# x + h and the output bias on VectorE in pieces of 256 columns where 512 stood

## The chip, the cores and the metric

One NeuronCore of a Trainium2 chip runs the whole program in one launch. The metric is the device time of an execution in microseconds (us), as the median of several; a profile shows one execution in more detail.

## The reference

The program is one layer of a graph network over N = 50,000 nodes of 128 features and E = 25,000 edges of 32 features, all in float32:

```
h   = relu(layernorm(x))
m   = relu(relu([h[src], h[dst], edge] @ Wm1 + bm1) @ Wm2 + bm2)      # one row per edge
agg = segment_sum(m, dst)                                             # one row per node
out = x + h + relu([h, agg] @ Wu1 + bu1) @ Wu2 + bu2
```

The change touches x + h + bu2, the part of the last line that needs nothing of the edges.

## The kernel before

The program has two parts. The first walks over nodes and edges at once in STEPS = 49 iterations: an iteration has 1024 nodes (two groups of 512 columns once transposed) and 512 edges, that is eight tiles of 128 rows of x gathered by edge end. The second part, not touched here, walks over 98 groups of 512 nodes, sums the messages of each group by matrix products with one-hot tiles, and writes the output. What the first part leaves for it lies in two scratch tensors in HBM: hu_scratch (h @ Wu1 of the node, with its bias) and xh_scratch (x + h + bu2, 512 KB for each iteration).

Each engine has an order of its own, written out by hand, and engines meet only at semaphores. Iterations overlap: while VectorE is in body s, it works on the statistics of nodes s and of edge ends s-1, and finishes x + h of nodes s-1.

VectorE (vector_1), body s, in this order: the small instructions of the statistics (L467 opens them), with eight bn_stats of the next nodes strewn between them (L446); a wait for ScalarE's square root (L595 there, L481 is the first instruction after it); more small instructions, and between them the two x + h (L506, from zn and xn into xh_o, one for each half h); rstd (L493) runs after the first of them and shift (L497) after the second; then the two additions of b_out to xh_o in place (L512); the normalisation of the eight gathered tiles (L520); from body 4 on a one-hot tile and the low part of one tile of messages for early sums (L529, L532), every fourth time an addition from PSUM (L538); and bn_stats over the next eight gathered tiles (L455), which wait for the gathers. Body 48 has its x + h and b_out after L520, body 49 has them at its very end.

TensorE (tensor_1) takes in body s the edge products of iteration s-2 (L735 to L741), the products of nodes s-1 with w_uh (L729), m2 (L745), the transposes of the gathered tiles that L520 has normalised (L713), the message product (L762), the two products of the early sums (L752, L754) and the transposes of nodes s (L722). ScalarE (scalar_1) opens a body with the issue of loads of nodes and edges and with the square root (L595); then follow copies out of PSUM (L619, L623), the node normalisation (L600, in two halves, with the two stores of iteration s-2 issued between them), relu copies of the transposed ends (L607), messages (L638) and relu copies of the transposed nodes (L614), the last of the body.

GpSimd (gpsimd_1) does little but gather: one indirect DMA for each tile (L369), eight for an iteration, into a ring of four iterations. It may be four iterations ahead of the transposes of the ends, and has at most three gathers in its queue.

Of the kernel before, what the change touches and what calls it, by code (L numbers as in the profile page):

```python
# [11 lines left out]
ALU = mybir.AluOpType  # L12
# [4 lines left out]
N, E, D, DE = 50000, 25000, 128, 32  # L17
# [42 lines left out]
def build(nc, x, ends, dst_rows, dst_cols, edge_t, wm1, bm1, wm2, bm2, wu1, bu1, wu2, bu2, out):  # L60
    with ExitStack() as ctx:
        def sb(name, shape, dt=F32, on=ctx):
            return on.enter_context(nc.sbuf_tensor(name, shape, dt))
# [4 lines left out]
        def sem(name):  # L68
            return ctx.enter_context(nc.semaphore(name))
# [13 lines left out]
        b_out = sb("b_out", [P, W])  # L83
# [11 lines left out]
        xh_o = sb("xh_o", [P, 2, 2, W])  # L95
# [17 lines left out]
        s_xs, s_xh = sem("x_and_h_summed"), sem("xh_ready")  # L113
# [95 lines left out]
        with ExitStack() as one:  # L209

            xg = sb("xg", [P, 4, 8, D], on=one)
            xn = sb("xn", [P, 4, 8, D], on=one)
            zn = sb("zn", [P, 2, 8, D], on=one)
# [219 lines left out]
            def vector_1(dve, tiles):  # L433
# [68 lines left out]
                def x_plus_h(s, slot, h):  # L502

                    half = slot % 2

                    dve.tensor_tensor(xh_o[:, half, h, :].rearrange("p (j d) -> p j d", j=4),  # L506
                                      zn[:, half, 4 * h:4 * h + 4, :], xn[:, slot, 4 * h:4 * h + 4, :], ALU.add
                                      ).then_inc(s_xs, 1)

                def add_b_out(s, slot, h):  # L510
                    dve.wait_ge(s_xs, 2 * s + h + 1)
                    dve.tensor_tensor(xh_o[:, slot % 2, h, :], xh_o[:, slot % 2, h, :], b_out[:], ALU.add  # L512
                                      ).then_inc(s_xh, 1)

                def normalise(s, slot):

# [23 lines left out]
                def body(s, slot, use):  # L540
# [11 lines left out]
                    def between(i):  # L552
                        if i < 8 and below(s, STEPS - 1):
                            stat_of_nodes(s + 1, after, i)
                        if i == 8 and at_least(s, 1):
                            dve.wait_ge(s_za, 2 * s)
                            if at_least(s, 3):
                                dve.wait_ge(s_sto[prev % 2], 64 * use + 32 * ((slot - 1) // 2))
                        if i in (8, 9) and at_least(s, 1):
                            x_plus_h(s - 1, prev, i - 8)  # L560
                        if i >= 10 and at_least(s, 1):
                            if not at_least(s, 2):
                                dve.wait_ge(s_w, 16 * 11)
                            add_b_out(s - 1, prev, i - 10)
# [533 lines left out]
```

## Time and profile before

| | |
|---|---|
| three executions | 776.51, 777.58, 777.83 us (median 777.58) |
| the profiled execution, its own time | 777.03 us |
| its span, first to last instruction | 775.3 us |
| granted TensorE clock, mean | 0.996 |
| busy share PE, DVE, ACT, POOL | 89%, 88%, 80%, 70% |
| x + h (L506), 98 instructions | 67.4 us, mean 689 ns |
| b_out (L512), 98 instructions | 62.9 us, mean 681 ns |
| gathers (L369), 392 instructions | 394.0 us, mean 1005 ns |

PE is TensorE, DVE VectorE, ACT ScalarE, POOL GpSimd. A busy share is an average over the whole span; the chain of waits follows the work that ended last back to what released it, and a timeline shows start and duration of each instruction. An instruction can start before the one ahead of it on its engine has ended: the duration that is shown is from its own start to its own end. The first part ends at about 530 us of the span.

### The profile page before, as it was taken

The page shows a single profiled execution, that of the slowest core. Times are in us where ns is not written, and L with a number is a line of the kernel's source. Part 1 is how long each engine was busy: PE and PEld are TensorE (multiplying, and loading weights), DVE is VectorE, ACT ScalarE, POOL GpSimd, SP SyncE. Part 2 cuts the span into 40 slices and gives each one's busy share as a digit, 9 for nine tenths or more (in the row PEclk, how much of TensorE's full clock was granted, in tenths as well). Part 3 has the DMA queues.
Part 4 walks back from the last instruction along what each step waited for, and adds up shares of the span by engine and source line. Part 5 has one row for each costly group of instructions (what it writes and reads, how often), then busy time and mean ns, then how long its engine had stood idle before and what let it go on. Part 6 is the DMA issues. An engine that isn't in the chain of part 4 may idle for free.

```text
span 775.3 us, 18396 instructions
## 1 busy us (share of the span) xinstructions
PE 690.5 (89%) x3154; PEld 419.1 (54%) x3155; DVE 685.0 (88%) x2348; ACT 623.9 (80%) x1434; POOL 541.6 (70%) x740
## 2 busy tenths in 40 slices
PE   0498999898999999999998899998999999999997
PEld 0244444454444444444444454445778887777675
DVE  3778999999999999999989899885999999988886
ACT  0577888888888888888888788887878888888885
POOL 7777777777777777777777777763676666555452
PEclk9999999999999999999999999999999999999999
DMA  5455666767666666656676667555879999999998
GB/s 149 127 183 201 235 234 207 238 220 242 216 224 208 230 220 230 231 203 233 219 247 216 206 210 247 194 181 199 250 235 301 336 341 348 353 351 350 357 359 286
DMA packets 102924, 190.34 MB, mean 246 GB/s; under 512 B 15481, under 2 KB 16892, under 8 KB 102896
## 3 DMA queue, kind: packets, MB, share of 16 engines
q1 hardware_dynamic: 49824, 87.46, 33.2%
q10 hardware_dynamic: 40528, 76.89, 27.2%
q0 software_dynamic: 12544, 25.72, 12.3%
q14 instruction: 22, 0.18, 0.1%
q8 instruction: 6, 0.10, 0.1%
HBM read 110.13 MB, written 79.87 MB: 245 GB/s over the span
## 4 chain that ended last, share of the span: by engine, by line
PE 30%; DMA 27%; issue 16%; DVE 10%; ACT 7%; POOL 3%; ACTq 3%; DVEq 2%; SPq 1%; POOLq 0%
DMA xg<-x_in,hu_i 24%; PE bank L1025 7%; PE bank L991 7%; PE bank L992 5%; POOL xg L369 3%; ACT zn L600 3%; DVE xg L520 3%; PE bank L762 2%; DVE hot L889 2%; PE bank L722 2%; PE bank L735 1%; PE bank L739 1%; PE bank L713 1%; PE bank L741 1%; PE bank L729 1%
## 5 line engine op out<-in xcount | busy, mean ns | idle before, releaser
L369 POOL DMA_INDIRECT xg<-x_in,hu_i x392 | 394.0, 1005 | 119.9 <-DMA xg<-x_in,hu_i 104.5
L859 POOL TENSOR_TENSOR low<-msgs,high 128x128 fp32r<-128x128 f32 x259 | 129.1, 510 | 86.3 <-ACT high L943 83.1
L600 ACT ACTIVATE zn<-xn,shift,rstd 128x128 f32<-128x128 f32 x392 | 160.2, 483 | 1.8 <-DVE shift L497 1.8
L991 PE MATMUL bank<-hot,low 128*128 128x512 f32 x259 | 116.4, 449 | 9.3 <-DVE hot L889 3.8
L889 DVE TENSOR_SCALAR hot<-node,dst_f,minus_base 128x512 fp32r<-128x512 f32 x185 | 103.1, 595 | 10.6 <-PE bank L992 5.6
L729 PE MATMUL bank<-ht,w_uh 128*128 128x512 f32 x196 | 105.7, 621 | 1.3 <-ACT ht L619 1.2
L1025 PEld LDWEIGHTS bank<-w_out,u_t 128*128 128x128 f32 x784 | 99.2, 191 | 13.9 <-issue 6.5
L520 DVE TENSOR_SCALAR xg<-xg,rstd,shift 128x128 f32<-128x128 f32 x392 | 106.6, 349 | 0.1
L1025 PE MATMUL bank<-w_out,u_t 128*128 128x128 f32 x784 | 105.2, 277 | 0.1
L992 PE MATMUL bank<-hot,high 128*128 128x512 f32 x259 | 103.0, 398 | 0.0
L713 PE MATMUL bank<-ident,xg 128*128 128x128 f32 x392 | 64.4, 289 | 39.0 <-DVE xg L520 39.0
L446 DVE BATCH_NORM_STATS2 bn<-xn 128x6 f32<-128x128 f32 x392 | 94.1, 275 | 0.2
L713 PEld LDWEIGHTS bank<-ident,xg 128*128 128x128 f32 x392 | 41.9, 142 | 90.6 <-DVE xg L520 88.8
L455 DVE BATCH_NORM_STATS2 bn<-xg 128x6 f32<-128x128 f32 x392 | 80.3, 275 | 9.8 <-DMA xg<-x_in,hu_i 9.5
L943 ACT ACTIVATE high<-msgs 128x128 fp32r x259 | 70.0, 297 | 13.2 <-issue 12.0
L722 PE MATMUL bank<-ident,zn 128*128 128x128 f32 x392 | 52.9, 279 | 29.1 <-ACT zn L600 29.1
L912 DVE TENSOR_TENSOR hu_i<-bank,hu_i 128x512 f32<-128x512 f32 x98 | 66.8, 681 | 13.1 <-PE bank L992 10.6
L619 ACT ACTIVATE ht<-bank,b_u 128x512 f32<-128x512 f32 x98 | 66.5, 678 | 10.8 <-PE bank L729 10.8
L991 PEld LDWEIGHTS bank<-hot,low 128*128 128x128 f32 x259 | 49.3, 190 | 41.0 <-issue 20.2
L923 DVE TENSOR_TENSOR xh_o<-bank,xh_i 128x512 f32<-128x512 f32 x98 | 66.5, 679 | 1.9 <-PE bank L1025 0.9
L506 DVE TENSOR_TENSOR xh_o<-zn,xn 128x512 f32<-128x512 f32 x98 | 67.4, 689 | 0.0
L722 PEld LDWEIGHTS bank<-ident,zn 128*128 128x128 f32 x392 | 46.9, 143 | 36.0 <-issue 28.6
(92 smaller groups left out, 1128.5 us busy)
## 6 DMA issues: line engine op xcount, KB each, us to landing
hu_i<-hu_scratch SPq DMA_DIRECT2D x98, 256.0 KB, 4.4
xh_i<-xh_scratch SPq DMA_DIRECT2D x98, 256.0 KB, 4.4
out<-xh_o SPq DMA_DIRECT2D x97, 256.0 KB, 4.4
hu_scratch<-ht ACTq DMA_DIRECT2D x48, 512.0 KB
xh_scratch<-xh_o ACTq DMA_DIRECT2D x48, 512.0 KB
xn<-x_in ACTq DMA_DIRECT2D x44, 512.0 KB, 3.5
xg<-x_in,hu_i POOLq DMA_INDIRECT x392, 2.6
edge<-edge_t_in ACTq DMA_DIRECT2D x45, 64.0 KB, 3.1
```

What stands on the lines that cost most here:

```text
L369: pool.indirect_dma_start(xg[:, slot, t, :], None, x, bass.IndirectOffsetOnAxis(ap=ends_all[:, s, t:t + 1], axis=0), engine_sem=s_made).th ...
L446: return dve.bn_stats(bn[:, slot % 2, 8 + t, :], xn[:, slot, t, :])
L520: ins = dve.tensor_scalar(xg[:, slot, t, :], xg[:, slot, t, :], rstd[:, half, t:t + 1], shift[:, half, t:t + 1], ALU.mult, ALU.add)
L600: ins = act.activation(zn[:, slot % 2, t - 8, :], xn[:, slot, t - 8, :], ACT.Relu, bias=shift[:, slot % 2, t:t + 1], scale=rstd[:, slot % ...
L713: ins = pe.transpose(p_tr[q][:, j * P:(j + 1) * P], xg[:, slot, 4 * q + j, :], ident[:])
L722: ins = pe.transpose(p_tr[2 + q][:, j * P:(j + 1) * P], zn[:, slot % 2, 4 * q + j, :], ident[:])
L729: pe.matmul(p_hu[:], w_uh[:], ht[:, slot % 2, 2 + n, :], start=True, stop=True).then_inc(s_hus, 1)
L859: return pool.tensor_tensor(low[:, at, :], msgs[:, k, :], high[:, at, :].bitcast(F32), ALU.subtract)
L889: return dve.tensor_scalar(hot[:, at, :], node[:], dst_f[:, bass.ds(k, 1)], minus_base[:, bass.ds(g, 1)], ALU.subtract, ALU.is_equal)
L991: pe.matmul(to, low[:, at, :], hot[:, at, :], start=start, stop=False, skip_group_check=True)
L992: return pe.matmul(to, high[:, at, :], hot[:, at, :], start=False, stop=stop, skip_group_check=True)
L1025: ins = pe.matmul(to[:, j * D:(j + 1) * D], u_t[:, slot % 2, j * P:(j + 1) * P], w_out[:], start=True, stop=True)
```

## The change

Each x + h of 512 columns becomes two instructions of 256 columns one after the other, and so does each addition of b_out. The semaphore of the pair is raised by its second piece. An iteration has eight such instructions in place of four, with the same elements; nothing else changes, neither the order of the rest, nor the waits, nor the second part.

```diff
-                    dve.tensor_tensor(xh_o[:, half, h, :].rearrange("p (j d) -> p j d", j=4),
-                                      zn[:, half, 4 * h:4 * h + 4, :], xn[:, slot, 4 * h:4 * h + 4, :], ALU.add
-                                      ).then_inc(s_xs, 1)
+                    for c in range(2):
+                        of = slice(4 * h + 2 * c, 4 * h + 2 * c + 2)
+                        ins = dve.tensor_tensor(xh_o[:, half, h, 2 * D * c:2 * D * (c + 1)].rearrange("p (j d) -> p j d", j=2),
+                                                zn[:, half, of, :], xn[:, slot, of, :], ALU.add)
+                    ins.then_inc(s_xs, 1)
 
                 def add_b_out(s, slot, h):
                     dve.wait_ge(s_xs, 2 * s + h + 1)
-                    dve.tensor_tensor(xh_o[:, slot % 2, h, :], xh_o[:, slot % 2, h, :], b_out[:], ALU.add
-                                      ).then_inc(s_xh, 1)
+                    for c in range(2):
+                        of = slice(2 * D * c, 2 * D * (c + 1))
+                        ins = dve.tensor_tensor(xh_o[:, slot % 2, h, of], xh_o[:, slot % 2, h, of], b_out[:, of], ALU.add)
+                    ins.then_inc(s_xh, 1)
```

## Rows read from the trace of the kernel before

**Rows 1.** Page, part 4: shares of the span, by line, of the chain that ended last.
```profile
DMA xg<-x_in,hu_i 24%; PE bank L1025 7%; PE bank L991 7%; PE bank L992 5%; POOL xg L369 3%; ACT zn L600 3%; DVE xg L520 3%; PE bank L762 2%; DVE hot L889 2%; PE bank L722 2%; PE bank L735 1%; PE bank L739 1%; PE bank L713 1%; PE bank L741 1%; PE bank L729 1%
```

**Rows 2.** Chain of waits, 104.9 to 115.6 us: start us, us, what.
```profile
105.23 0.05 DVE r L481
...
105.94 0.08 DVE xh_o L506
...
107.92 0.36 DVE xh_o L512
...
108.78 1.45 DVE xg L520 x6
...
110.72 0.66 PE bank L713 x4
...
114.86 0.32 ACT sd L595
...
115.20 0.06 DVE r L481
```

**Rows 3.** Chain of waits at other places of 27 to 175 us.
```profile
34.83 0.68 DVE xh_o L512
...
64.44 0.06 DVE r L481
...
135.17 0.06 DVE r L481
...
165.81 0.06 DVE r L481
```

**Rows 4.** Timeline of DVE, 160 to 182 us: start us, us, engine, line, operation.
```profile
166.49 0.69 DVE L506 TENSOR_TENSOR xh_o<-zn,xn 128x512 f32<-128x512 f32 x1
167.10 0.17 DVE L493 SCALAR_TENSOR_TENSOR rstd<-r 128x16 f32<-128x16 f32 x1
...
167.93 1.28 DVE L512 TENSOR_TENSOR xh_o<-xh_o,b_out 128x512 f32<-128x512 f32 x2
169.14 2.13 DVE L520 TENSOR_SCALAR xg<-xg,rstd,shift 128x128 f32<-128x128 f32 x8
...
171.64 0.28 DVE L532 TENSOR_TENSOR low_e<-msgs,high_e 128x128 fp32r<-128x128 f32 x1
171.84 1.63 DVE L455 BATCH_NORM_STATS2 bn<-xg 128x6 f32<-128x128 f32 x8
...
177.26 0.68 DVE L506 TENSOR_TENSOR xh_o<-zn,xn 128x512 f32<-128x512 f32 x1
```

**Rows 5.** Timeline of DVE, 12.5 to 23 us.
```profile
18.59 0.36 DVE L408 TENSOR_TENSOR zn<-zn 98x196 f32<-98x196 f32 x1
18.87 0.35 DVE L409 TENSOR_TENSOR zn<-zn 98x196 f32<-98x196 f32 x1
```

**Rows 6.** Timeline of DVE at four starts of an iteration (L467).
```profile
184.33 0.21 DVE L467 TENSOR_TENSOR pair<-bn 128x32 f32<-128x32 f32 x1
...
346.43 0.20 DVE L467 TENSOR_TENSOR pair<-bn 128x32 f32<-128x32 f32 x1
...
386.91 0.18 DVE L467 TENSOR_TENSOR pair<-bn 128x32 f32<-128x32 f32 x1
...
512.02 0.18 DVE L467 TENSOR_TENSOR pair<-bn 128x32 f32<-128x32 f32 x1
```

**Rows 7.** Waits, whole run: who waited for whom, us in total, times, longest.
```profile
DVE r L481 <- ACT sd L595: 33.4, 42, 3.7
...
DVE bn L455 <- DMA xg<-x_in,hu_i: 9.5, 10, 1.5
```

**Rows 8.** Page, part 5, gathers (busy, mean ns, idle); then timeline of POOL.
```profile
L369 POOL DMA_INDIRECT xg<-x_in,hu_i x392 | 394.0, 1005 | 119.9 <-DMA xg<-x_in,hu_i 104.5
...
172.38 0.94 POOL L369 DMA_INDIRECT xg<-x_in,hu_i  x1 [0.30 <-DMA xg<-x_in,hu_i]
...
177.38 1.39 POOL L369 DMA_INDIRECT xg<-x_in,hu_i  x1 [0.30 <-DMA xg<-x_in,hu_i]
```

## The prediction

> **What bounds the kernel now.** I read the page first. All engines but POOL are busy above 80%, so no share names the bound. The chain that ended last does: its largest line is the gathers, 24% of the span [rows 1], some 186 us. In order of time these stand in one stretch, from about 171 to 438 us; ahead of it and behind it the chain runs through VectorE, TensorE and ScalarE. The change touches only VectorE in the first part, so I need what paces VectorE there.
>
> The chain in a stretch where the gathers are not on it shows a loop of one iteration [rows 2]: from the reciprocal at 105.23 us (L481) through x + h (L506) and both b_out additions (L512) to the normalisation of the gathered tiles (L520), then TensorE's transposes (L713), and by way of its products and ScalarE's copies to the square root (L595), which lets the next reciprocal start at 115.20. All four instructions that are to be cut stand in this loop, with nothing beside them: a loop takes 115.20 - 105.23 = 9.97 us. Between 64.44 and 165.81 the chain comes through L481 ten times (the first and the last in [rows 3]), once in each of eleven bodies but one: behind 115.20 the next is 135.17 [rows 3], two bodies later. That is a second path, through TensorE and ScalarE for two bodies with one passage of VectorE; it takes 19.97, as long as two of the first loop, so the first has no slack against it and becomes the longer one as soon as it grows.
>
> The waits say how this loop stands to the gathers. VectorE waits for gathered rows only 10 times, 9.5 us in all, and for the square root 33.4 us in 42 times [rows 7]. Four starts of an iteration give the pace: from 184.33 to 346.43 us are 16 bodies, 162.10 / 16 = 10.13 us each. The gathers take (394.0 + 119.9) / 49 = 10.49 us for an iteration [rows 8], so they are the slower, but they begin ahead (the ring lets them be four iterations ahead), and VectorE eats the lead up by 0.36 us a body. From 386.91 to 512.02 are 12 bodies, 125.11 us, where the loop's pace would have taken 12 x 10.13 = 121.57: the gathers hold the first part back by 3.5 us, in its last quarter alone [rows 6].
>
> **The change, part by part.** What two pieces cost is the distance from start to start, not the duration. A 512 x + h starts at 166.49 and the next instruction at 167.10, while it lasts 0.69: a distance of 0.61. Two b_out additions last 1.28 together and 0.68 for one, so they stand 0.60 apart, and L520 follows 1.21 behind the first [rows 4]. Of 128 columns, L532 is followed after 171.84 - 171.64 = 0.20 [rows 4]; of 196 columns, L408 after 18.87 - 18.59 = 0.28 [rows 5]. The line through 0.20 and 0.60 rises by 0.40 / 384 = 1.04 ns for a column and leaves 0.067 us for the instruction itself; it gives 0.27 at 196, beside 0.28. At 256 columns it gives 0.333, two pieces 0.667 where one of 512 took 0.60.
>
> - x + h, four pieces for two: 2 x 0.067 = 0.13 us on the loop. rstd and shift stand behind them and start that much later; they have nothing to hide under.
> - b_out, four pieces for two: 2 x 0.067 = 0.13 us on the loop. The first piece still waits for a sum that ended at least two pieces before.
> - The semaphores come with the second piece. xh_ready releases ScalarE's store of xh, about 0.27 late; the loop is as late, so the store moves with it. The load of nodes that waits for x + h is issued a body later and feels nothing.
> - The same elements move, the same DMAs are issued, the second part has the same instructions.
>
> So 0.27 us for a body. On the path are body 1 (its b_out is on the chain, 34.83 us [rows 3]), and bodies 4 to 47; in 2 and 3 the chain goes through TensorE and ScalarE, body 48 has its sums behind L520 and body 49 at its end, where TensorE's last products set the time. That is 45 x 0.267 = 12.0 us. Against it stand the 3.5 us that the gathers cost now: at 10.13 + 0.27 = 10.40 us a body the loop is late by 12 us at the end of the first part, and the gathers, even if they stay at 10.49, lose only 0.09 us of their lead in a body where they lost 0.36 before and had lost all of it only by 387 us; none is late any more. Sum 12.0 - 3.5 = 8.5 us. The profiled execution took 777.03 us (span 775.3 and 1.7 around it), so 785.5. It lies 0.55 under the median of the three, which the range covers.
>
> Bounds of the unshown cost, an instruction of 256 columns. Below: no cost of its own, 0.30 apart; then the pieces are free and only what the gathers gain is left, down to -3.5 us, 773.5. Above: each piece stands alone for its whole duration, between 0.28 at 128 and 0.68 at 512 columns [rows 4], 0.41; two are 0.83, 0.23 more than 0.60, and 45 x 4 x 0.23 - 3.5 = 38 us, 815. I take 0.333, since three sizes of rows lie on its line, and keep 0.06 to 0.08 for the fixed part: 45 x 4 x 0.06 = 10.8 and x 0.08 = 14.4, less 3.5, 784.3 to 787.9.
>
> The Trainium skill bears on this in two of its rules. In "VectorE: DVE Perf Modes", section "The DRAIN you can't avoid", the next operation does not start until the pipe has emptied. Rows 4 disagree: 0.60 from start to start at a duration of 0.68. The same page, in its section on the TRN2 errata, advises tiles of at least 512 elements, as a fixed cost is paid by each instruction, and gives an fp32 tensor_tensor (N + 151) / 0.96 ns: an estimate of 0.157 us for each cut, 180 x 0.157 - 3.5 = 25 us slower. That is a duration, and the rows on distance decide.
>
> **The rivals.**
>
> *The gathers set the time and get faster* (the other side). A gather that starts while x + h runs takes longer: 1.39 us at 177.38, 0.12 behind the start of an L506, where one beside other work takes 0.94 [rows 4, 8]. It seems to wait for that instruction's end, so a piece half as long would let it go sooner. At 0.94 + 0.30 an iteration of gathers would take 9.92 against 10.49 now, so at most half a microsecond an iteration could go. For it: 24% of the chain. Against: VectorE waits for them in the last quarter alone, so only 3.5 us are to be had, whatever they gain. It decides from a price of the pieces under 3.5 / 45 = 0.08 us a body, 0.02 for a cut instruction; free, it gives 773.5. "SBUF - State Buffer" of the Trainium skill (section "Who interferes with whom") has a mechanism for it: a VectorE instruction with two SBUF inputs and a GpSimd instruction that reads SBUF exclude each other for the whole instruction. The 1.39 agrees.
>
> *The pieces hide in a wait.* VectorE idles 33.4 / 42 = 0.80 us at L481 [rows 7]. If the square root's time came from the two-body path alone, a longer VectorE passage would count once in two bodies: 6.0 - 3.5 = 2.5 us, 779.5; wholly hidden, 777.0. For it: the chain goes that way once, 115.20 to 135.17. Against: the other passages come through L713 and ScalarE, and the root itself then moves with the pieces.
>
> *The pieces don't overlap*: 815, as above. For it: nothing but durations. Against: rows 4.
>
> **How the numbers follow.** The forecast 0.70, with its own range 781 to 790; half hidden 0.09 (779.5) and wholly hidden 0.07 (777.0); the gathers' gain 0.10 (773.5 to 775.5); no overlap 0.04. A measurement of this kernel tells 0.2%, 1.6 us, from no change. Slower: 0.70 + 0.09 + 0.04 = 0.83, less a little for cheap pieces, 0.82; within 0.2%: 0.07 and that little, 0.08; faster 0.10. The range that holds 8 in 10 reaches to the half-hidden case: 778.5 to 790.
>
> **What would show it.** In the changed profile: pieces of about 0.41 us that start 0.33 apart; a pace of 10.4 us between starts of iterations through the whole first part; waits for gathered rows near nothing; L481's wait no shorter; the end of the first part some 8 us later and the second part as long as before. The forecast is wrong if the pace stays at 10.13, if the pieces stand 0.30 or 0.41 apart, or if the gathers' line still leads the chain.

## The result, and the profile after

The changed kernel takes 806.0 us (median, 798.9 to 807.8) where the kernel before takes 778.4 in the same runs: 1.034 times, 95% interval 1.031 to 1.037. The direction was forecast; 28 us stand where 8.5 were forecast, outside the range. The profiled execution took 801.54 us (span 799.8), 24.5 more than that of before.

The pieces cost VectorE what the sum said. The time came in on POOL. The page, part 4 (the chain that ended last, by line) and part 5 (gathers: busy, mean ns, idle time ahead), answer to [rows 1, 8]:

```profile
DMA xg<-x_in,hu_i 46%; POOL xg L369 8%; DVE hot L893 2%; PE bank L995 2%; ACT dist L956 2%; PE bank L996 2%; PE bank L1029 2%; ACT high L947 2%; DMA hu_i<-hu_scratch 1%; DVE xh_o L927 1%; DVE hu_i L916 1%; DVEq L192 1%; POOLq L192 1%; ACT u_t L980 1%; POOL low L863 0%
...
L369 POOL DMA_INDIRECT xg<-x_in,hu_i x392 | 420.3, 1072 | 119.9 <-DMA xg<-x_in,hu_i 104.5
```

The gathers' share of the chain went from 24% to 46%. The same 392 gathers are busy for 420.3 us where it was 394.0, 26.3 more, with the same idle time; their pace is (420.3 + 119.9) / 49 = 11.02 us an iteration instead of 10.49. The last gather ends 26.5 us later (543.4 instead of 516.9), and from there to the end of the span it is 256.4 us instead of 258.4. So the second part loses nothing, and in the profiled execution the longer gathers account for the whole loss.

The waits answer to [rows 7]. VectorE now waits for gathered rows, and less for the square root:

```profile
DVE bn L455 <- DMA xg<-x_in,hu_i: 36.2, 31, 2.1
...
DVE r L481 <- ACT sd L599: 18.6, 25, 2.1
```

One iteration of the changed kernel, first DVE and then POOL (start us, us, engine, line, operation), answers to [rows 4]:

```profile
199.26 0.76 DVE L508 TENSOR_TENSOR xh_o<-zn,xn 128x256 f32<-128x256 f32 x2
...
200.03 0.75 DVE L508 TENSOR_TENSOR xh_o<-zn,xn 128x256 f32<-128x256 f32 x2
...
200.78 1.42 DVE L516 TENSOR_TENSOR xh_o<-xh_o,b_out 128x256 f32<-128x256 f32 x4
...
199.49 1.02 POOL L369 DMA_INDIRECT xg<-x_in,hu_i  x1 [0.30 <-DMA xg<-x_in,hu_i]
200.81 2.21 POOL L369 DMA_INDIRECT xg<-x_in,hu_i  x1 [0.30 <-DMA xg<-x_in,hu_i]
```

A gather that meets nothing takes 0.94 us. A longer one is read here as one that waits and then takes its 0.94, so its end less 0.94 is the time at which it is let in. Worked out so, that time lies about 0.12 us ahead of the recorded end of the addition that it waited for. The gather at 199.49 starts 0.23 behind the first x + h piece, is let in when that ends (199.49 + 1.02 - 0.94 = 199.57) and ends at 200.51; the next one follows 0.30 later, at 200.81. That is 0.03 behind the start of the first b_out piece, and it lasts 2.21: it is let in at 203.02 - 0.94 = 202.08, when the fourth piece is done (recorded end 200.78 + 1.42 = 202.20). It waited not for one instruction but for the run of four.

In the kernel before the same two gathers meet the sums elsewhere:

```profile
156.53 0.69 DVE L506 TENSOR_TENSOR xh_o<-zn,xn 128x512 f32<-128x512 f32 x1
...
157.91 1.28 DVE L512 TENSOR_TENSOR xh_o<-xh_o,b_out 128x512 f32<-128x512 f32 x2
...
156.74 1.29 POOL L369 DMA_INDIRECT xg<-x_in,hu_i  x1 [0.30 <-DMA xg<-x_in,hu_i]
158.33 1.07 POOL L369 DMA_INDIRECT xg<-x_in,hu_i  x1 [0.30 <-DMA xg<-x_in,hu_i]
```

The first is let in at the end of the 512 x + h, 0.82 before b_out starts, so that its successor starts 0.94 + 0.30 later, 0.42 behind the start of b_out, and waits 0.13.

Taken over all gathers (duration less 0.944, by what VectorE ran when the gather started): beside x + h they waited 14.2 us before and 5.1 after, as the rival on the gathers had it; beside b_out 3.6 before and 30.0 after. That is not all: beside the one-hot tile (L529 of the kernel before) it went from 3.6 to 9.4, and beside the normalisation (L520) from 1.5 to 4.9. The four changes, -9.1, +26.4, +5.8 and +3.4, add up to 26.5, about the 26.3 of the busy time.

The rule of the Trainium skill that the prediction named ("SBUF - State Buffer", section "Who interferes with whom") has the later of two contenders wait until the first one's instruction finishes. The waits beside x + h agree, up to 0.53 us beside 512 columns. The 1.27 us beside four pieces of 0.34 do not.

### The profile page after: what moved, and what is told of

Read it like the earlier page. It is cut to its first block, busy times and chain, and to the rows that moved or that the text cites. A ratio compares the mean times of both kernels' runs of the same rounds, so it can differ in the third digit from the quotient of the medians.

```text
span 799.8 us, 18592 instructions
## 1 busy us (share of the span) xinstructions
PE 690.1 (86%) x3154; PEld 419.5 (52%) x3155; DVE 697.8 (87%) x2544; ACT 630.4 (79%) x1434; POOL 567.7 (71%) x740
## 4 chain that ended last, share of the span: by engine, by line
DMA 47%; issue 23%; POOL 8%; PE 7%; DVE 5%; ACT 4%; DVEq 2%; POOLq 2%; ACTq 1%; SPq 0%
DMA xg<-x_in,hu_i 46%; POOL xg L369 8%; DVE hot L893 2%; PE bank L995 2%; ACT dist L956 2%; PE bank L996 2%; PE bank L1029 2%; ACT high L947 2%; DMA hu_i<-hu_scratch 1%; DVE xh_o L927 1%; DVE hu_i L916 1%; DVEq L192 1%; POOLq L192 1%; ACT u_t L980 1%; POOL low L863 0%
## 5 line engine op out<-in xcount | busy, mean ns | idle before, releaser
L369 POOL DMA_INDIRECT xg<-x_in,hu_i x392 | 420.3, 1072 | 119.9 <-DMA xg<-x_in,hu_i 104.5
L455 DVE BATCH_NORM_STATS2 bn<-xg 128x6 f32<-128x128 f32 x392 | 80.5, 277 | 36.2 <-DMA xg<-x_in,hu_i 36.2
L508 DVE TENSOR_TENSOR xh_o<-zn,xn 128x256 f32<-128x256 f32 x196 | 74.1, 419 | 0.0
L516 DVE TENSOR_TENSOR xh_o<-xh_o,b_out 128x256 f32<-128x256 f32 x196 | 69.6, 414 | 0.0
```

Source lines behind the costliest of these rows:

```text
L369: pool.indirect_dma_start(xg[:, slot, t, :], None, x, bass.IndirectOffsetOnAxis(ap=ends_all[:, s, t:t + 1], axis=0), engine_sem=s_made).th ...
```

## The experiments

The expectations name theories by letters. A: the loss lies in the run of four b_out pieces alone. B: it lies in any cut of a sum. C: a gather loses the end of an instruction with two SBUF inputs when another stands right behind it. D: where the gather starts decides, not the neighbour. E: the cut of x + h shifts the gathers against b_out, so that they start right behind its start. F: the number of pieces makes the loss. Each ratio is to the kernel before in runs on the same chip.

| kernel | us | ratio, 95% | gathers busy, us |
|---|---|---|---|
| changed | 806.0 | 1.034 (1.031 to 1.037) | 420.3 |
| x + h cut alone | 798.5 | 1.023 (1.020 to 1.025) | 415.4 |
| b_out cut alone | 779.2 | 0.999 (0.997 to 1.001) | 386.5 |
| half the gathers, nothing cut | 768.3 | 0.990 (0.988 to 0.993) | 186.3 |
| half the gathers, changed | 783.2 | 1.007 (1.004 to 1.010) | 185.9 |
| changed, b_out 0.2 later | 797.5 | 1.027 (1.025 to 1.030) | 402.9 |
| nothing cut, b_out 0.4 later | 813.5 | 1.046 (1.042 to 1.051) | 431.0 |
| changed, memsets between b_out pieces | 789.8 | 1.015 (1.013 to 1.017) | 393.8 |
| b_out among the bn_stats of the ends | 785.1 | 1.009 (1.006 to 1.012) | 397.7 |
| all sums among bn_stats, 256 columns | 783.5 | 1.004 (1.002 to 1.006) | 401.3 |
| the same, 512 columns | 784.6 | 1.006 (1.003 to 1.008) | 400.4 |
| b_out among bn_stats, memset behind the one-hot tile | 783.3 | 1.005 (1.003 to 1.006) | 397.4 |
| the same with x + h cut | 778.3 | 0.998 (0.996 to 0.999) | 393.2 |

**One half of the change at a time.** The first kernel cuts x + h alone, the second b_out alone:

```diff
-                    dve.tensor_tensor(xh_o[:, half, h, :].rearrange("p (j d) -> p j d", j=4),
...
+                    for c in range(2):
...
+                        ins = dve.tensor_tensor(xh_o[:, half, h, 2 * D * c:2 * D * (c + 1)].rearrange("p (j d) -> p j d", j=2),
...
```

```diff
-                    dve.tensor_tensor(xh_o[:, slot % 2, h, :], xh_o[:, slot % 2, h, :], b_out[:], ALU.add
...
+                    for c in range(2):
...
+                        ins = dve.tensor_tensor(xh_o[:, slot % 2, h, of], xh_o[:, slot % 2, h, of], b_out[:, of], ALU.add)
...
```

> x + h in pieces of 256, b_out in 512 as before. Theory A (only the run of four b_out pieces keeps the gathers out; after a cut of x + h a gather is let in at the end of a piece): gathers (L369) fall from 394 us busy to about 385, since the x + h share of their waiting falls from 14 us to about 5 as in the changed kernel; VectorE's loop grows by 0.13 us a body; 777.0 + 45 x 0.133 - 3.5 = about 780. Theory B (any cut of a sum gives the gathers more contests, and each costs): half of the loss is here, gathers about 407 us busy, about 790 us.

> b_out in pieces of 256, x + h in 512 as before. Theory A: all of the gathers' loss is here, about 26 us more waiting beside b_out than before and none less beside x + h: gathers about 420 us busy or more, 803 to 812 us. Theory B: half of the loss, gathers about 407 us busy, about 790 us. By the prediction's own sum (loop alone): 777.0 + 6 - 3.5 = 779.5.

Both theories fell, A with the sign reversed. The cut of x + h alone costs 2.3%; the cut of b_out alone costs nothing that can be measured (the sum had 2.5 us, the interval ends at 0.5), and its gathers are busy for 7.5 us less than before. VectorE waits for none of them there. Part of that is their place: only 24 gathers start beside x + h where it was 47, and they wait 6.3 us there instead of 14.2. Yet with x + h cut and b_out in 512, the gathers still lose their time beside b_out: 28.5 us there. The timeline of this kernel, DVE and then POOL:

```profile
179.49 0.76 DVE L508 TENSOR_TENSOR xh_o<-zn,xn 128x256 f32<-128x256 f32 x2
...
181.01 1.28 DVE L514 TENSOR_TENSOR xh_o<-xh_o,b_out 128x512 f32<-128x512 f32 x2
...
179.68 1.05 POOL L369 DMA_INDIRECT xg<-x_in,hu_i  x1 [0.30 <-DMA xg<-x_in,hu_i]
181.04 2.07 POOL L369 DMA_INDIRECT xg<-x_in,hu_i  x1 [0.30 <-issue]
```

The gather at 179.68 is let in at the end of the first piece, 1.22 before b_out starts; its successor starts 0.03 behind that start and takes 2.07. Of the gathers from 60 us on, 16 start within 0.05 us behind the start of b_out, and all 16 wait 1.12 to 1.14 us, to the end of both uncut additions. In the kernel before none starts there. That gave theory E: the x + h pieces set an end 1.22 us ahead of b_out, and 1.22 is by chance the 0.94 + 0.30 that a gather takes with its successor's start.

**Moving b_out against x + h.** The first of these cuts as the change does, the second cuts nothing. Both move bn_stats of the next nodes from ahead of x + h to ahead of b_out: the first moves one, as shown, the second two (6 stands for 7).

```diff
-                        if i < 8 and below(s, STEPS - 1):
+                        if i < 7 and below(s, STEPS - 1):
                             stat_of_nodes(s + 1, after, i)
+                        if i == 10 and below(s, STEPS - 1):
+                            for t in range(7, 8):
+                                stat_of_nodes(s + 1, after, t)
```

> The changed kernel, with the eighth bn_stats of the next nodes (0.2 us, L446) moved from ahead of x + h to right ahead of the first b_out piece: the same instructions on the loop, but b_out starts 0.2 us later against the ends of the x + h pieces. Theory E (phase: a gather let in at the end of an x + h piece ends at a fixed time, its successor starts 0.03 us behind the start of b_out and waits for the whole run): the successors now start ahead of b_out or in the middle of a piece, the long waits go, gathers 385 to 395 us busy, the loop's 10.40 us a body bind: about 786 us. Theory F (the number of pieces, wherever they start): gathers near 420 us busy, 800 to 807 us.

> The kernel before, nothing cut, with the last two bn_stats of the next nodes (0.4 us) moved from ahead of x + h to right ahead of b_out. In the kernel before, a gather let in at the end of the first x + h has its successor start 0.43 us behind the start of b_out; here that falls to about 0.03 us behind it. Theory E: these wait about 1.1 us for both b_out, gathers rise to 410 us busy or more, time 790 to 798 without any instruction being cut. Theory F: the same instructions, so the time of before, within 3 us.

The second shows that the place alone is enough for such a loss: with no instruction cut and none added, the kernel is 4.6% slower, more than by the change. Its timeline:

```profile
158.59 0.69 DVE L506 TENSOR_TENSOR xh_o<-zn,xn 128x512 f32<-128x512 f32 x1
...
160.36 1.27 DVE L512 TENSOR_TENSOR xh_o<-xh_o,b_out 128x512 f32<-128x512 f32 x2
...
158.81 1.28 POOL L369 DMA_INDIRECT xg<-x_in,hu_i  x1 [0.30 <-DMA xg<-x_in,hu_i]
160.40 2.06 POOL L369 DMA_INDIRECT xg<-x_in,hu_i  x1 [0.30 <-DMA xg<-x_in,hu_i]
```

Against the kernel before, the successor starts 0.04 behind b_out instead of 0.42. From 60 us on 24 gathers start so, and 22 wait 1.11 to 1.12 us. Beside b_out the gathers wait 36.6 us instead of 3.6, VectorE waits 39.0 us for gathered rows, and the last gather ends 36.9 us later than in the kernel before, as much as the gathers are longer (431.0 instead of 394.0). So it is again the gathers that set the time. Theory F falls.

The first kernel missed its 786: 797.5. No gather starts within 0.05 us behind the start of b_out any more, and the gathers got shorter, but not as far as expected: 402.9 us busy where 385 to 395 were forecast, 17.7 of them waits beside b_out. Fourteen gathers still wait 0.70 us or more there, to the end of the run, from places 0.16 or 0.25 behind the start of a piece. Yet VectorE waits for none of them; the loop sets the time, at 10.64 us a body. From x + h to b_out it is 1.72 us instead of 1.52. With 0.20 more a body the sum is 777.0 + 45 x (0.267 + 0.20) - 3.5 = 794.5. That the moved bn_stats saved nothing where it was taken away, as it had covered a wait there, fits this and is not shown. The run bears E out in part on the gathers, and not on the time.

**The loop alone.** Half of the gathers left out, in the kernel before and in the changed one, so that POOL is never late. Four of the eight gathered tiles then hold zeros or old data.

```diff
-                    for t in range(8):
-                        n = 8 * s + t
+                    for t in range(4):
+                        n = 4 * s + t
...
```

> The kernel before, with four of the eight gathers of an iteration left out (the other four tiles hold zeros or what was there), so that the gathers need some 5.2 us an iteration and cannot set the pace: the loop of VectorE alone. By the prediction's sum it loses the 3.5 us that the gathers hold it back: about 774 us, 10.1 us a body throughout; if the gathers' contests cost VectorE more than that, lower.

> The changed kernel with the same four gathers left out. By the prediction's sum the pieces cost 45 x 0.267 = 12 us here and nothing else: 12 us over the uncut kernel with half its gathers, about 786. If the pieces themselves are hidden: the same as that kernel; if they cost what the change showed without the gathers: 25 us over it.

768.3 and 783.2 us: the pieces cost 14.9 us without the gathers, where the sum had 12.0. The starts of iterations (DVE), 16 bodies apart, first uncut, then cut:

```profile
182.19 0.20 DVE L469 TENSOR_TENSOR pair<-bn 128x32 f32<-128x32 f32 x1
...
343.37 0.19 DVE L469 TENSOR_TENSOR pair<-bn 128x32 f32<-128x32 f32 x1
```

```profile
189.11 0.20 DVE L469 TENSOR_TENSOR pair<-bn 128x32 f32<-128x32 f32 x1
...
354.69 0.20 DVE L469 TENSOR_TENSOR pair<-bn 128x32 f32<-128x32 f32 x1
```

161.18 / 16 = 10.07 and 165.58 / 16 = 10.35: 0.28 us a body, forecast 0.27. The uncut one is 7.8 us below the kernel before (776.1 in the same runs), where the sum had the gathers' cost at 3.5. Of the difference, 45 x (10.13 - 10.07) = 2.7 us is the pace, an estimate from the two traces; what the rest is stays open. The cut one stands 7.1 us above the kernel before: with the gathers out of the way the change costs about what was forecast. In the complete changed kernel the pace over the same bodies is (359.99 - 186.71) / 16 = 10.83, of which 0.48 is thus the gathers'.

**Something between the pieces.** The changed kernel with a memset of one column between the b_out pieces, three a body.

```diff
+                        if h or c:
+                            dve.memset(gap[:, 2 * h + c - 1:2 * h + c], 0.0)
                         ins = dve.tensor_tensor(xh_o[:, slot % 2, h, of], xh_o[:, slot % 2, h, of], b_out[:, of], ALU.add)
```

> The changed kernel with a memset of one column (0.06 us) between the four b_out pieces, three in a body. Theory C (a gather loses the end of a piece when the next piece with two SBUF inputs stands right behind it; any other instruction between lets it in): waiting beside b_out falls from 30 us to 10 or less, gathers about 385 to 398 us busy; the loop is 10.40 + 0.18 = 10.58 us a body, 777.0 + 45 x 0.45 - 3.5 = about 794 us, now bound by the loop. Theory D (where the gather starts decides, the neighbour doesn't): gathers stay near 420 us busy, 800 us or more.

789.8 us: with more instructions it is faster than the changed kernel (1.015 against 1.034 of the kernel before). Gathers still start 0.03 behind b_out, but are let in at the end of the first piece:

```profile
194.68 0.76 DVE L519 TENSOR_TENSOR xh_o<-xh_o,b_out 128x256 f32<-128x256 f32 x2
195.05 0.06 DVE L518 MEMSET gap<- 128x1 f32 x1
...
194.71 1.21 POOL L370 DMA_INDIRECT xg<-x_in,hu_i  x1 [0.30 <-DMA xg<-x_in,hu_i]
```

All 11 that start within 0.05 behind b_out wait 0.25 to 0.27 us, where 14 of 17 in the changed kernel waited 1.26 to 1.27 (the other three 0.26). The place is the same, so D falls: what stands between the pieces decides too. Whether it is the memset itself or the gap that it makes is not told apart, as the pieces now stand 0.344 us apart instead of 0.335. Beside b_out it is 3.7 us in all, but 13.7 beside the normalisation, where the changed kernel had 4.9. The memsets hide almost wholly: the pace is 10.46 us a body, and VectorE waits for no gathered row.

As a rule of its own C does not hold even for b_out. In the kernel before, 26 gathers start 0.42 to 0.52 us behind the start of the first b_out, and all 26 are let in at its end, although the second stands right behind. With b_out cut alone, 42 of the 44 that start in the second of the four pieces are let in at that piece's end. So a run without anything between can keep a gather out to its end, but need not.

**Looking for an order that beats both.** If neighbours and the loop are what costs, sums flanked by other work should cost little. b_out between bn_stats of the gathered tiles (behind is called in stat_of_ends after bn_stats t):

```diff
+                        if behind is not None and t < 7:
+                            behind(t)
...
+                    def behind(t):
+                        if t in (1, 5):
...
+                            add_b_out(s - 1, prev, t // 4)
```

> Nothing cut. The two b_out of 512 columns moved out of the loop, each to between two bn_stats of the gathered tiles (L455), so that neither has a neighbour with two SBUF inputs. Theory C: no wait of a gather beside b_out is above 0.6 us, x + h as before (14 us), gathers about 390 to 400 us busy; the loop loses 1.2 us, so the gathers set the pace at 10.4 to 10.5 us an iteration: 770 to 777 us. Theory D: some gathers wait 1.1 us again, gathers above 405 us, 785 us or more.

And all sums so, x + h between bn_stats of the next nodes in the wait for the square root, in pieces of 256 (the plan shown: n is a bn_stats of nodes, x a piece of x + h by half and piece; the second line gives the bn_stats behind which a b_out piece stands) and of 512:

```diff
+                    plan = {0: ['n0'], 1: ['n1'], 2: ['x00', 'n2'], 3: ['x01', 'n3'], 4: ['x10'], 5: ['n4'], 6: ['x11'], 7: ['n5'], 8: ['n6'], 9: ['n7']}
+                    pieces = {0: (0, 0), 2: (0, 1), 4: (1, 0), 6: (1, 1)}
```

> All sums in pieces of 256 as in the changed kernel, but each piece stands between bn_stats: x + h among those of the next nodes, b_out among those of the gathered tiles. Eight pieces a body as in the changed kernel. Theory C: no wait above 0.34 us beside a sum; a gather meets a piece in 8 x 0.335 / 10.2 = a quarter of cases and waits 0.17 us, 17 us in all, gathers about 390 us busy; the loop is below 10 us, VectorE is busy about 9.8 us a body; the gathers' pace, about 10.3 us: 765 to 772 us, faster than both kernels. Theory F (the number of pieces makes the loss): gathers near 420 us busy, 800 us.

> The same places for sums of 512 columns, four a body as in the kernel before. Theory C: no wait above 0.6 us; a gather meets a sum in 4 x 0.6 / 10.2 = 24% of cases and waits 0.3 us, 28 us in all: gathers about 398 us busy, 770 to 778 us, some 5 to 10 us above the same order in pieces of 256.

All three missed, 0.4 to 0.9% slower than the kernel before, and in all three VectorE waits 30 to 44 us for gathered rows. No number of pieces shows (783.5 and 784.6, eight and four a body), so F falls again. Long waits beside b_out are gone, but the gathers are busy for 398 to 401 us: 9.6 us in the first and 13.0 in the second now go to gathers that start beside the one-hot tile (L529 of the kernel before) and wait through the low part (L532) right behind it, another pair of neighbours. Two more kernels take the first of these orders and put a memset between the two; the second of them also cuts x + h, in its old place:

```diff
+                    dve.memset(gap[:], 0.0)
                     dve.wait_ge(s_ehi, s - 3)
                     dve.tensor_tensor(low_e[:], msgs[:, k, :], high_e[:].bitcast(F32),
```

> The order with b_out of 512 between the bn_stats of the gathered tiles, which was 1.1% slower than the kernel before or 0.6 to 1.2% by its interval, and where gathers still waited 10 us beside the one-hot tile (L529) and the low part (L532) that stand right behind each other; now with a memset of one column between these two. Theory C (a gather loses only to a neighbour that stands right behind): those 10 us fall below 4, gathers from 398 to about 391 us busy, time 6 to 7 us less than with that order, 772 to 779. Theory D: unchanged, 785.

> The same with x + h in pieces of 256 in their place in the loop: the share of x + h in the gathers' waiting falls from 10 to 5 us, as in the changed kernel, while b_out and the early tile have no neighbour that keeps a gather out. Theory C: gathers about 385 us busy, the first part ends 8 to 10 us earlier than the kernel before: 768 to 773 us, with the very cut of x + h that alone cost 2.2%. Theory F (the cut costs wherever it stands): 790 us or more.

In the first the memset does what C says. Two gathers, each 0.19 to 0.20 behind the start of a one-hot tile (at 194.93 and 182.87), without and with it:

```profile
195.13 1.36 POOL L369 DMA_INDIRECT xg<-x_in,hu_i  x1 [0.30 <-DMA xg<-x_in,hu_i]
```

```profile
183.06 1.18 POOL L370 DMA_INDIRECT xg<-x_in,hu_i  x1 [0.30 <-DMA xg<-x_in,hu_i]
```

Without it all 23 gathers that start beside the one-hot tile wait 0.41 to 0.43 us, to the end of the low part; with it all 20 wait 0.20 to 0.23 and are let in at the end of the one-hot tile. Their sum falls from 9.6 to 4.3 us. For the time it gained nothing clear: the gathers stay at 397.4 us busy, as the waits moved back beside x + h (12.3 us, 9.7 without the memset), b_out (4.9, 3.9) and the normalisation (4.3, 3.1). With the cut of x + h, gathers are at 393.2 and the time is 0.998 of the kernel before (0.996 to 0.999), a little faster than both kernels though not the 768 to 773 expected. The very cut that alone cost 2.3% gains 0.6% in this order (778.3 against 783.3).

## Why the prediction was wrong

- **The cost of the pieces** was right. They stand 0.335 us apart and last 0.41 (forecast 0.333 and 0.41), and the loop grew by 0.28 us a body (0.27); taken alone it is 14.9 us (12.0).
- **The loop as what binds** was nearly right for the kernel as it stood: VectorE waits for gathered rows only from 385 us on. What the gathers cost there was put at 3.5 us; with half of them left out the kernel gains 7.8. The loop was then taken to stay the bound, with the gathers just under it. Slower was the right way, and the loop would have made it slower too (783.2 with half the gathers against 776.1), but it is not what set the measured time.
- **The step that failed** is the one that says that the gathers, "even if they stay at 10.49, lose only 0.09 us of their lead in a body". That their pace could get worse was not priced. It went to 11.02, a term of +26.3 us in gathers' time that stands nowhere in the sum; where gathers bind, it takes the place of the loop's 12.0 and of the gain of 3.5, and less the 2.0 by which the second part is shorter it gives the 24.5 of the profiled execution.
- **The rival on the gathers** looked at the right place with the wrong sign. A shorter piece does let a gather go sooner beside x + h (14.2 to 5.1 us). What it does to the next gather was not followed: released 1.22 us ahead of b_out instead of 0.82, the successor starts at the beginning of b_out and loses a whole run. The rows gave where the successor would start: 1.39 us at one gather, and 0.94 + 0.30 from there. That it would then lose a whole run they did not show, as no gather of the kernel before starts near the start of b_out.
- **What would show it**: waits for gathered rows did not go to nothing, they rose to 36.2 us, and L481's wait fell to 18.6; the end of the first part moved by 26 and not 8 us. The gathers' line leads the chain with 46%, which the prediction had named as a sign of being wrong. The second part kept its length to within 2 us.

What stays open: what decides whether a gather is let in between two additions that stand right behind each other. In the changed kernel 21 of the 22 that waited at the first of two x + h pieces were let in at its end, but only 3 of the 17 that start with a b_out run; neither the place alone nor the neighbour alone accounts for all of it. Also why a wait that is taken away at one place comes back at others, so that orders without long waits beside b_out still hold the gathers near 400 us; that they take up fixed places against VectorE's work was seen, not taken apart.

## What to carry to other kernels

Where one engine's instruction waits for another's at a shared resource, look up not only how long it waits but where its successor then starts: in a loop these places repeat, and a small shift can put the successor at the worst place in every iteration. When two paths stand within a few per cent of each other, price both signs for the second path before a cost on the first is summed. A run of like instructions can be opened by a tiny other one between them, and that is cheap to try; the time need not follow, as the waits can come back at another place.

## What the runs showed of the hardware

- A gather (GpSimd indirect DMA) beside two-input additions on VectorE can wait for the whole run: 1.12 us for two of 512 columns (38 of the 40 that start within 0.05 us behind the run, from 60 us on, in two kernels), 1.27 for four of 256 (14 of 17). A memset of one column between them (0.06 us) brought the latter to 0.25 to 0.27 (11 of 11).
- From other places in a run it need not wait for all of it: 26 of 26 that started 0.42 to 0.52 us behind the first of two additions of 512 columns were let in at its end.
- A gather that starts beside the one-hot tile waited through the low part right behind it in 23 of 23 cases (0.41 to 0.43 us), and with a memset between the two in none of 20 (0.20 to 0.23 us).
- Moving two bn_stats of 0.2 us each (0.4 together), with no work added, changed the time by 4.6%.
- VectorE's additions in fp32 stand 0.60 us apart at 512 columns and 0.335 at 256, while they last 0.68 and 0.41.
